# A new static order of the steps on all five engines of a fused decoder block

### What is the reference?

```python
def reference(x, ctx, mask, ...):                      # x, ctx: (32, 128, 256) float32
    x = layernorm(x + attn(x, ...))                    # part a, and the experts of part b
    x = layernorm(x + xattn(x, ctx, ctx, mask, ...))   # parts b and c
    x = layernorm(x + ffn(x, ...))                     # part c
    return x

def attn(h, ...):
    x = zrms(h, w_ln1)
    q, k, v, z = split(x @ W_qkvz)                     # 512, 512, 1024, 1024 columns
    b, a = split(x @ W_ba, 2)
    beta, g = sigmoid(b), -exp(A_log) * softplus(a + dt_bias)
    q, k, v = split(silu(causal_dwconv(concat([q, k, v]), conv_w)))   # 4 taps
    core = gated_delta_rule(l2norm(q) * DK ** -0.5, l2norm(k), v, g, beta)
    core = rms(core) * gate_norm_w * silu(z)
    h = h + core @ W_out
    x = zrms(h, w_ln2)
    route = top2(softmax(x @ W_router))                # 8 experts
    experts = silu(x @ W_gate_e) * (x @ W_up_e) @ W_down_e
    return h + sum(route * experts)

def xattn(q, k, v, mask, ...):                         # 16 heads of 16
    s = (q @ Wq.T + bq) @ (k @ Wk.T + bk).T / sqrt(16)
    return softmax(where(mask, s, -1e8)) @ (v @ Wv.T + bv) @ Wo.T + bo

def ffn(x, ...):                                       # 16 columns of 64 neurons, best one kept
    logits = l2norm(x) @ l2norm(col_emb).T + sigmoid(gelu(x @ w1 + b1) @ w2 + b2)
    cols = gelu(x @ W_cols + b_cols) * (one_hot(argmax(logits)) * softmax(logits))
    return layernorm(cols @ proj_w + proj_b + x) * ln_g + ln_b
```

### What does the change do?

Only the five lists of `ORDER` change: the order of the steps on each engine, and where a round starts and ends, which shows as changed lags. A list that begins with another step, with the lags after it raised by one, describes the same sequence from another starting point, so the two lists have to be compared from a common step. Read from the same step `b_w1`, PE differs in these places:

- `b_k` comes after `a_dec1 b_y1T a_dec0` instead of ahead of them, and `b_y1T` lies between the two `a_dec`;
- `a_vT1` and `c_pT0` move: `a_vT1` from ahead of `b_q` to behind `c_pT0`, and `c_pT1`, `a_st`, `a_lb0` and `a_lb1` change places around it;
- `a_xT` and `a_ba` come one expert matmul group earlier, `a_vT0` one later;
- in part c, `a_z1` comes ahead of `c_c0`, `c_wT` ahead of `c_c1`, and `c_pj0`, `c_pj1` ahead of `b_oT0`, `b_oT1`.

On DVE, `b_y1` comes ahead of the convolution step `a_conv01` instead of behind it, and `b_k` ahead of `a_conv11` and `a_conv12`. `a_zin`, `a_lower` and both `a_la` come between `c_max1` and `c_max2`, together with `c_y4`; `a_u1` and `a_ss` come later. ACT, POOL and the DMA issues on SP are reordered too. Operations, buffers and the waits in each step are unchanged.

```diff
@@ -111,22 +111,25 @@
 
 
 ORDER = dict(
-    pe="b_w1@2 b_cT@2 a_qkv3@1 a_qk@1 b_x2T@2 b_v@2 b_router@2 a_vT0@1 b_gu0@2 b_gu1@2 b_gu2@2 a_xT b_gu3@2 a_ba "
-       "b_dn0@2 b_dn1@2 a_qkv0 a_qkv1 b_k@2 a_dec1 a_dec0 b_y1T@2 a_vT1@1 b_q@2 c_s a_kk a_la0@1 a_ss a_la1@1 "
-       "c_pT0 c_pT1 a_st a_lb0@1 a_lb1@1 c_pT2 a_pa@1 c_pT3 a_pb@1 c_R c_pv a_mt@1 c_xo w_cen@1 a_sz0@1 a_sz1@1 "
-       "a_o0@1 c_y2T a_o1@1 c_h a_z0 c_lg c_c0 c_c1 c_wT a_z1 c_spread a_qkv2 b_oT0 c_pj0 b_oT1 c_pj1 b_w0".split(),
-    act="c_c0@3 c_te@3 c_wT@3 c_c1@3 a_z1@1 b_oT0@2 a_qkv2@1 b_oT1@2 b_sum@2 a_mix2@1 b_cT@2 a_qkv3@1 b_x2T@2 "
-       "b_rl@2 a_z0@1 a_sum w_gate@0 b_rt@2 b_sg0@2 a_xT a_mix3@1 b_sg1@2 a_ba a_ln a_seg a_qkv0 a_qkv1 a_dec1 "
-       "b_y1T@2 a_dec0 a_mix0 a_mix1 b_q@2 a_sq c_exp0 a_st w_cen@1 c_exp1 c_exp2 c_exp3 c_pT0 c_pT1 a_zf@1 "
-       "a_zo@1 c_R a_mt@1 a_sz0@1 a_sz1@1 c_y2T a_o0@1 c_h a_o1@1 c_lt".split(),
-    dve="c_gc0@3 c_gc1@3 c_weight@3 a_conv20@1 a_conv21@1 a_conv22@1 c_sum3@3 b_hid@2 c_y3@3 b_x2@2 b_v@2 b_top@2 "
-       "a_u0@1 a_conv30@1 a_conv31@1 a_score@1 a_xn w_gate@0 a_conv32@1 b_act0@2 b_act1@2 b_ys0@2 b_ys1@2 "
-       "a_conv00 a_conv01 b_y1@2 a_conv02 a_conv10 a_conv11 a_conv12 b_k@2 a_zin@1 c_max0 c_max1 a_lower c_max2 "
-       "a_u1@1 a_la0@1 c_max3 a_la1@1 a_ss a_lb0@1 a_lb1@1 w_spread@1 c_pT0 a_pa@1 c_rec c_pT1 a_lt w_cen@1 c_ao "
-       "a_low@1 c_sum2 c_y2 c_lb w_cenT@1 w_out@1 a_core0@1 c_route c_y4@3 a_core1@1".split(),
-    pool="a_osc1@2 c_y2b@3 a_sub0@1 a_sub1@1 c_ln2@3 b_rs@2 c_ln3@3 b_xh@2 a_xr@1 a_sub2@1 a_x w_res@0 b_rd@2 "
-       "b_rt@2 a_ga a_rq@1 a_g b_ln0@2 a_sc w_cen@1 w_pack@1 b_y1b@2 b_mask c_ln1 c_rx a_osc0@1 c_sig".split(),
-    sp="a_in@1 c_out@4 a_w1@1 a_w2@1 b_in a_l1 a_l2".split(),
+    pe="w_cen@2 a_lb1@2 a_vT1@2 c_pT1@3 a_pa@2 c_pT2@3 a_st@1 c_pT3@3 a_pb@2 c_R@3 c_pv@3 a_mt@2 c_xo@3 a_sz0@2 "
+       "a_sz1@2 a_o0@2 c_y2T@3 a_o1@2 c_h@3 a_z0@1 c_lg@3 a_z1@1 c_c0@3 c_wT@3 c_c1@3 c_spread@3 a_qkv2@1 "
+       "c_pj0@3 b_oT0@2 c_pj1@3 b_oT1@2 b_w0@2 b_w1@2 b_cT@2 a_qkv3@1 a_qk@1 b_x2T@2 b_v@2 b_router@2 b_gu0@2 "
+       "a_vT0@1 b_gu1@2 a_xT b_gu2@2 a_ba b_gu3@2 b_dn0@2 b_dn1@2 a_qkv0 a_qkv1 a_dec1 b_y1T@2 a_dec0 b_k@2 "
+       "b_q@2 c_s a_kk a_la0@1 a_ss a_la1@1 a_lb0@1 c_pT0".split(),
+    act="c_c1@3 c_te@3 a_qkv2@1 b_oT0@2 b_oT1@2 w_cen@1 a_mix2@1 b_sum@2 b_cT@2 a_qkv3@1 b_x2T@2 a_z1@1 b_rl@2 "
+       "a_sum b_sg0@2 b_rt@2 a_xT b_sg1@2 a_ba a_z0@1 w_gate@0 a_mix3@1 a_ln a_seg a_qkv0 a_qkv1 b_y1T@2 a_dec1 "
+       "a_dec0 b_q@2 a_mix0 a_mix1 a_sq c_exp0 a_st c_exp1 c_exp2 c_exp3 c_pT0 c_pT1 a_zf@1 a_zo@1 c_R a_mt@1 "
+       "a_sz0@1 a_sz1@1 c_y2T a_o0@1 c_h a_o1@1 c_lt c_c0 c_wT".split(),
+    dve="c_max1@3 a_zin@2 a_lower@1 a_la0@2 c_y4@4 a_la1@2 c_max2@3 c_max3@3 a_lb0@2 a_lb1@2 a_pa@2 c_pT0@3 "
+       "a_u1@2 c_rec@3 a_ss@1 w_spread@2 c_pT1@3 c_ao@3 a_low@2 c_sum2@3 c_y2@3 a_lt@1 c_lb@3 w_cenT@2 c_route@3 "
+       "a_core0@2 a_core1@2 c_gc0@3 c_gc1@3 a_conv20@1 w_out@2 w_cen@1 a_conv21@1 c_weight@3 c_sum3@3 a_conv22@1 "
+       "b_hid@2 c_y3@3 b_x2@2 b_v@2 a_score@1 b_top@2 a_xn a_u0@1 a_conv30@1 b_act0@2 a_conv31@1 a_conv32@1 "
+       "b_act1@2 b_ys0@2 b_ys1@2 w_gate@0 a_conv00 b_y1@2 a_conv01 a_conv02 a_conv10 b_k@2 a_conv11 a_conv12 "
+       "c_max0".split(),
+    pool="b_rd@4 a_sub1@3 b_rt@4 a_ga@2 a_sub2@3 a_g@2 b_ln0@4 b_y1b@4 b_mask@4 a_rq@3 a_sc@2 c_ln1@4 c_rx@4 "
+       "c_y2b@4 w_res@1 w_cen@2 w_pack@0 a_osc0@3 c_sig@4 a_osc1@3 a_sub0@2 c_ln2@4 b_xh@3 b_rs@3 a_xr@2 c_ln3@4 "
+       "a_x@1".split(),
+    sp="b_in@2 c_out@4 a_l1@1 a_l2@1 a_in@1 a_w1@1 a_w2@1".split(),
 )
 
 
```

### What did one profiled run look like?

One profiled execution on the slowest core, in us unless ns is written; L12 is line 12 of the kernel. 1 busy time (PEld: TensorE's weight loads), 2 busy tenths in 40 slices (PEclk: granted clock), 3 DMA queues, 4 the chain that ended last, 5 costly groups with the idle time before them and its releaser, 6 DMA issues.

```text
span 2214.6 us, 57042 instructions
## 1 busy us (share of the span) xinstructions
PE 2018.0 (91%) x20842; PEld 1712.5 (77%) x20842; DVE 1523.5 (69%) x4652; ACT 1449.3 (65%) x4290; POOL 1042.2 (47%) x2741
## 2 busy tenths in 40 slices
PE   4599999999999999999999999999999999999986
PEld 3477887777887778888778788777888877888774
DVE  3377667777677777776777766777777677777643
ACT  3477666776666776766776666677666677666542
POOL 1544554444454444555444445444445544445421
PEclk7799999999999999999999999999999999999986
DMA  7000010010010011011011011001001101101000
GB/s 235 12 15 12 16 17 11 12 18 15 15 18 14 10 18 17 13 17 18 7 17 17 13 17 17 12 12 18 15 14 17 17 7 17 17 12 17 15 4 5
DMA packets 228214, 43.91 MB, mean 20 GB/s; under 512 B 211776, under 2 KB 225104, under 8 KB 227168
## 3 DMA queue, kind: packets, MB, share of 16 engines
q1 hardware_dynamic: 227936, 40.27, 9.5%
HBM read 29.62 MB, written 10.62 MB: 18 GB/s over the span
## 4 chain that ended last, share of the span: by engine, by line
PE 60%; DVE 25%; ACT 7%; issue 4%; SPq 2%; POOL 2%; DMA 0%; DVEq 0%; POOLq 0%; ACTq 0%
DVE acc L1088 11%; PE bank_b L699 10%; PE bank_b L803 5%; PE bank_a L525 5%; DVE y1p L1217 4%; PE bank_b L707 3%; PE bank_a L512 3%; PE bank_a L637 3%; ACT prob L995 3%; PE bank_a L644 3%; PE bank_a L569 2%; PE bank_b L826 2%; PE bank_b L660 2%; PE bank_b L748 2%; PE bank_b L773 2%
## 5 line engine op out<-in xcount | busy, mean ns | idle before, releaser
L1088 DVE SCALAR_TENSOR_TENSOR acc<-ypad,convw,acc 128x128 f32<-128x128 f32 x1536 | 446.7, 364 | 75.1 <-ACT acc L882 75.1
L1398 POOL TENSOR_TENSOR rqk<-sse,nhalf 128x8 f32<-128x8 f32 x32 | 53.2, 1663 | 469.3 <-DVE sse L1093 469.3
L512 PE MATMUL bank_a<-xnT,wqkvz 128*128 128x128 f32 x2048 | 250.0, 279 | 2.4 <-DVE u L1164 2.4
L512 PEld LDWEIGHTS bank_a<-xnT,wqkvz 128*128 128x128 f32 x2048 | 242.7, 195 | 5.2 <-issue 3.6
L995 ACT ACTIVATE prob<-bank_b,nmax 128x128 f32<-128x128 f32 x512 | 180.1, 394 | 19.9 <-DVE nmax L1238 19.9
L1531 POOL TENSOR_SCALAR lnv<-mv 128x1 f32<-128x1 f32 x128 | 27.7, 217 | 280.6 <-DVE mv L1178 278.2
L1456 POOL TENSOR_TENSOR wsub<-wsub,tsub 128x112 f32<-128x112 f32 (+6 forms) x448 | 141.1, 315 | 35.1
L1453 POOL TENSOR_TENSOR tsub<-lsub,wsub 128x112 f32<-128x112 f32 (+6 forms) x448 | 132.9, 297 | 32.7
L882 ACT ACTIVATE acc<-bank_a,convw 128x128 f32<-128x128 f32 x512 | 145.9, 377 | 0.0
L699 PE MATMUL bank_b<-x2T,wg 128*128 128x128 f32 x1024 | 126.4, 277 | 0.0
L803 PE MATMUL bank_b<-y2T,wc 128*128 128x128 f32 x1024 | 126.2, 283 | 0.0
(11 more groups left out here) (255 smaller groups left out, 5417.3 us busy)
## 6 DMA issues: line engine op xcount, KB each, us to landing
xin<-in_x_dram SPq DMA_DIRECT2D x32, 128.0 KB, 2.1
lower_rows<-diag SPq DMA_DIRECT2D x32, 128.0 KB, 3.0
lsub<-lower_rows SPq DMA_DIRECT2D x128, 32.0 KB, 2.1
zraw<-inverse_rows SPq DMA_DIRECT2D x32, 128.0 KB, 2.5
cin<-in_ctx_dram SPq DMA_DIRECT2D x32, 128.0 KB, 2.6
out_dram<-yout SPq DMA_DIRECT2D x32, 128.0 KB, 2.1
wqkvz<-in_wqkvz_dram SPq DMA_DIRECT2D x6, 512.0 KB, 7.6
inverse_rows<-wsub SPq DMA_DIRECT2D x128, 16.0 KB, 1.9
```

Source lines behind the costliest of these rows:

```text
L512: last = mm(A[bank][:, b * P:(b + 1) * P], wqkvz[:, c, o:o + P], xnT[:, c, :], start=(c == 0), stop=(c == KC - 1))
L1088: stt(acc[:, c, :], ypad[:, c, k:k + P], convw[:, c, k:k + 1], acc[:, c, :], ALU.mult, ALU.add).then_inc(conv.sem, 1)
```

### How long did it take before?

| what | value |
|---|---|
| device time, median of 3 runs | 2217.8 us (2208.71 to 2221.39) |
| span of the profiled execution | 2214.6 us |
| busy share of the span: PE, DVE, ACT, POOL | 91%, 69%, 65%, 47% |
| mean granted TensorE clock over the span | 0.944 |
| PE busy from 500 to 1000 us, granted clock there | 472.5 of 500 us, 0.97 |
| PE busy from 0 to 120 us | 66.6 of 120 us |
| chain that ended last, share by engine | PE 60%, DVE 25%, ACT 7%, issue 4%, others 4% |

### What was predicted before the run?

The prediction took PE to bound the kernel. Its terms, 1.5 + 0.4 + 0.5 - 0.8 = 1.6 us a round, gave 51 us in 32 rounds and a forecast of 2166 us, range 2115 to 2218 us.

### Faster or slower?

The edit cost 3.0% of the run time.

The new order takes 2276.95 us (median of 4 runs, 2272.31 to 2290.12), the kernel before 2213.35 us beside it: a ratio of 1.030, 95% interval 1.025 to 1.035. It is slower.

What follows compares the result with a forecast made beforehand.

Steps and rivals of the forecast that it cites:

- What bounds the kernel, and the largest wait: PE bounds the kernel; its largest wait is the score step's for the keys, 39.9 us in 24 rounds, 1.66 a round.
- The keys come 1.5 us earlier: On DVE, evacuating kT ahead of the last eight convolution instructions ends it near 1061.3 instead of 1062.84 us.
- PE's wait comes back as time: At PE's score step, the 1.5 us by which keys come earlier was counted as 1.5 us less time a round.
- The exponentials: On PE, transposes taken out of the key stretch fill about 0.4 us a round of the wait for exponentials.
- 0.8 us deducted for late row maxima: DVE's five steps between the second and third row maximum can delay ACT's exponentials; 0.8 us a round taken off.
- The clock: A tighter order keeping PE at full clock in the key stretch in half the rounds gives about 0.5 us a round.
- The rival in the prediction: Late row maxima stall ACT's exponentials 2.5 us a round beyond the gain, clock falls elsewhere: about 2250 us; slower 0.12.

### Why was the prediction wrong?

The prediction was 2166 us, faster; the kernel takes 2277 us, a ratio of 1.030 (1.025 to 1.035). The main cause is the new order of POOL. With three places on POOL put back (one-time steps, triangular substitution, bias add with mask products) and the new orders of PE, ACT, DVE and the DMA queue kept, the kernel takes 2202.6 us, 0.9979 of the kernel before (0.996 to 0.9997).

- **What bounds the kernel, and the largest wait: right.** PE is busy nine tenths of the time, and its wait for the keys was the largest: 39.9 us in 24 rounds, from 300 to 1900 us. It isn't a term of the loss: after the change it is 31.3 us.
- **The start: left out of the sum.** The sum counted only steady rounds. The change puts POOL's one-time weight packing into its first round, and with it POOL's wait for the weights of parts b and c, ahead of the scale of the first input rows. The first transpose moved from 8.6 to 53.0 us. With only the one-time steps put back, 28.7 us return (2248.3 us). The new lags stood in the diff: `w_pack@0` beside `a_x@1`.
- **"The keys come 1.5 us earlier": mis-sized.** Measured from the first expert down projection of the round (1048.50 us before, 1030.89 us after), the keys ended at 14.34 us before (1062.84 us) and at 13.88 us after (1044.77 us): 0.46 us earlier. Two things were taken over from the old order, and POOL's new order changed both. Twelve convolutions were priced at 0.27 us each, but POOL does the bias add and the mask products beside them, and they take 4.07 us instead of 3.25 us. And POOL's value for the normalization came at 8.41 us instead of 7.91 us, because parts of the substitution stand ahead of it. With only the bias add and the mask products put back, the kernel is some 30 us faster (2243.5 us, a ratio of 1.016 instead of 1.030) and the wait for the keys from 300 to 1900 us falls to 11.1 us. With only the substitution put back, the value is there at 7.6 us and the keys end 0.8 us earlier. With all three places put back, the keys end 2.1 us earlier than in the kernel before. The reverse, moving the bias add and the mask products early in the kernel before, costs 76 us.
- **"PE's wait comes back as time": wrong even without POOL.** With the three places on POOL put back, the wait for the keys from 300 to 1900 us is down from 39.9 to 0.7 us, yet PE's idle time isn't smaller: 4.3 us a round instead of 3.6 us, in other waits. Made alone in the kernel before, the move of the keys costs 24 us (2241.7 us, 1.0079 to 1.0133 as a ratio): the last eight convolutions come later, ACT does their silu ahead of the queries, and PE's wait of 1.66 us for the keys became one of 2.8 us for the queries. In the new order ACT has the queries ahead of the silu, and there the early keys are needed: with the keys put behind the convolutions again, and the start and the substitution put back, PE waited 72.5 us for them from 300 to 1900 us. One wait and the order of one engine can't be priced apart from the orders of the others.
- **The exponentials: 0.4 us a round won, 0.8 us deducted for late row maxima.** PE's wait for exponentials did fall by about 0.4 us a round (14.8 to 5.8 us), but new waits took its place. The deduction priced something that did not happen: ACT's idle time for row maxima fell from 19.9 to 2.7 us over the span.
- **The clock: right in direction, but not for the reason given.** In the new kernel the granted clock from 300 to 1900 us is 0.97 instead of 0.96, and PE's busy time 61.3 instead of 62.1 us a round. With the three places on POOL put back they are 1.00 and 60.8 us, 1.3 us less than before; 0.5 us had been allowed. The reason given was a tighter order, and PE's idle time rose instead, from 3.6 to 5.5 and to 4.3 us a round; why the clock was higher is not shown. In that last kernel 0.6 us a round remain as a gain: 15 us between the spans of the two profiled executions (2214.6 and 2199.8 us), 6 us between the medians (2208.51 and 2202.63 us).
- **The rival in the prediction: its direction came true, its mechanism didn't.** It let late row maxima hold the exponentials back. The first maximum began earlier after the down projection (15.90 instead of 16.84 us) and the third later (20.33 instead of 19.87 us), but ACT hardly waited for either. The exponentials began 1.3 us later (19.04 instead of 17.77 us) because the convolutions ended late: silu, squares and table load run without a gap up to the first exponential at 1049.93 us. Moving `zin` back ahead of the row maxima left the time where it was (1.0308, 1.0269 to 1.0347).

The sum of the parts, by the ratios to the kernel before: start 1.52%, bias add with mask products 1.41% and substitution 0.43% make 3.36%, and all three together gave 3.20%. The substitution's share alone is not settled; its interval (1.0217 to 1.0295) overlaps that of the new order. The bias add and the mask products were moved together; in the trace the first two convolutions, beside the bias add, take 1.08 instead of 0.62 us, over half of the 0.82 us. That the 4.3 us of idle time a round which are left with the three places put back can be ordered away was not tried.

The Trainium skill, page "SBUF — State Buffer", section "Who interferes with whom", says that a VectorE instruction with two SBUF inputs contends with a GpSimd instruction that reads SBUF. The convolutions read `ypad` and `acc`, the bias add reads `y` and `rows` and the mask products read the mask, and this case's traces agree: twelve convolutions took 4.07 us beside these two steps and 3.25 us without them.

### What carries over to other kernels?

When a hand-pipelined order changes, read every engine's list, the idle ones too: an engine that is busy 47% of the time can still decide the end through what runs beside the critical engine. Price the first rounds by themselves, above all one-time steps that carry a wait for loads. And when the longest wait disappears, look for what PE would meet next before counting it as won: here undoing the longest new wait, 39.4 us for `zin`, left the time where it was.

### What did the runs show of the hardware?

- POOL and DVE can hold each other up in either direction. A bias add of 128x256 on POOL takes 0.77 us in the new order and 4.71 us where it is moved early in the kernel before: there sixteen convolutions run on DVE in 4.29 us without a gap, no slower than before. In one round of that same kernel it was the other way: 0.77 us for the bias add and 5.08 us for the sixteen convolutions. In the new order it was DVE that got slower: 1.08 instead of 0.62 us for the two convolutions at the bias add, and 0.36 us more over the ten that follow, beside the mask products, which read 8-bit values, and after them.
- Little time went with the lower clock here. Before, the granted clock was 0.96 on the mean from 300 to 1900 us and PE's busy time 62.1 us a round; at 1.00 the same matmuls were busy 60.8 us, in another order.
